# Relative attention: a sequence's outputs are stored at the end of the next sequence's first unit instead of in its second

## What was changed

The call that stores the outputs of sequence b - 1 moves in SyncE's program from the middle of unit g = 1 of sequence b to the end of unit g = 0. Nothing else is changed.

```diff
                     if unit_after(b, g, 2):
                         move_wrapped(*unit_after(b, g, 2))
-                    if g == 1 and has_previous(b):
-                        store_outputs(b - 1)
                     if unit_after(b, g, 1):
                         wait_apart(sp, s_ready, RUN * N + RUN // 2, passed)
                         load_queries(s_queries, s_queries_loaded, *unit_after(b, g, 1), 0)
                     if unit_after(b, g, 3):
                         wait_apart(sp, u_ready, UNIT * (N + 2) + UNIT // 2, passed)
                         load_queries(u_queries, u_queries_loaded, *unit_after(b, g, 3), 0)
+                    if g == 0 and has_previous(b):
+                        store_outputs(b - 1)
```

## What the kernel has to compute

```python
content_score = jnp.einsum('bhsp,bhtp->bhst', q + u, k)
pos_score = _relative_shift(jnp.einsum('bhsp,htp->bhst', q + v, pos))
score = (content_score + pos_score) / jnp.sqrt(jnp.float32(P))
weights = jax.nn.softmax(score, axis=-1)
out = jnp.einsum('bhst,bhtp->bhsp', weights, val)
out = out.transpose(0, 2, 1, 3).reshape(B, S, D)
return out @ Wo + bo
```

## The kernel as it stood

| | before |
|---|---|
| median of 3 runs | 3932.86 us |
| lowest to highest | 3915.05 to 3933.97 us |
| profiled execution: time, span | 3915.61 us, 3913.6 us |
| busy share PE, DVE, ACT, POOL | 81%, 70%, 57%, 53% |
| mean granted TensorE clock | 0.878 |

### One profiled run, no edit

One profiled execution on the slowest core, in us unless ns is written; L12 is line 12 of the kernel. 1 busy time (PEld: TensorE's weight loads), 2 busy tenths in 40 slices (PEclk: granted clock), 3 DMA queues, 4 the chain that ended last, 5 costly groups with the idle time before them and its releaser, 6 DMA issues. The chain is left out here.

```text
span 3913.6 us, 79874 instructions
## 1 busy us (share of the span) xinstructions
PE 3155.4 (81%) x22900; PEld 2562.8 (65%) x22900; DVE 2744.7 (70%) x8031; ACT 2233.3 (57%) x3242; POOL 2093.0 (53%) x2926
## 2 busy tenths in 40 slices
PE   7986789858997347898888888888888888378994
PEld 6873378757886225676676677677767676367883
DVE  7878978867776644676666667676766676477774
ACT  3433234336775126777677677677767675156773
POOL 2222111167466217676676676767667674375664
PEclk9996689968999677999899899899989899678997
DMA  9102000012686767877787787777778685312776
GB/s 386 69 10 90 0 11 0 14 40 69 196 246 208 225 211 176 194 186 190 177 193 171 174 205 169 188 184 191 185 173 201 167 194 126 115 44 87 243 244 224
DMA packets 574862, 604.57 MB, mean 154 GB/s; under 512 B 379361, under 2 KB 422385, under 8 KB 571058
## 3 DMA queue, kind: packets, MB, share of 16 engines
q0 software_dynamic: 313088, 307.66, 31.1%
q1 hardware_dynamic: 261426, 292.45, 25.3%
HBM read 186.82 MB, written 124.78 MB: 80 GB/s over the span
## 5 line engine op out<-in xcount | busy, mean ns | idle before, releaser
L1962 POOL DMA_DIRECT2D rel_score<-rel_padded x2048 | 1257.7, 623 | 592.8 <-DVE rel_neg_max L2119 544.6
L2069 ACT ACTIVATE all_x<-all_x,rel_neg_max 128x512 f32<-128x512 f32 x1024 | 739.6, 724 | 222.4 <-DVE rel_neg_max L2119 187.8
L2119 DVE CUSTOM_DVE_ANT_0 all_x<-rel_s,rel_score 128x512 f32<-128x512 f32 x1024 | 691.3, 684 | 216.2 <-PE rel_s L1995 150.7
L2125 DVE COPY all_x<-rel_tps 128x512 f32<-128x512 f32 x896 | 617.3, 689 | 273.5 <-PE rel_tps L2004 269.7
L1995 PE MATMUL rel_s<-rel_keys,rel_s_queries 128*128 128x512 f32 x1024 | 591.2, 578 | 231.4 <-DVE rel_neg_max L2119 129.1
L2063 ACT COPY rel_padded<-rel_u 128x1024 f32<-128x1024 f32 x512 | 522.4, 1020 | 367.8 <-PE rel_u L1981 361.0
L2004 PE MATMUL rel_tps<-all_ident,all_x 128*128 128x128 f32 x4096 | 571.6, 286 | 19.5 <-issue 16.1
L1995 PEld LDWEIGHTS rel_s<-rel_keys,rel_s_queries 128*128 128x128 f32 x1024 | 325.3, 318 | 374.6 <-DVE rel_neg_max L2119 265.4
L2004 PEld LDWEIGHTS rel_tps<-all_ident,all_x 128*128 128x128 f32 x4096 | 513.8, 148 | 69.9 <-issue 31.3
L1981 PE MATMUL rel_u<-rel_pos,rel_u_queries 128*128 128x512 f32 x1024 | 475.4, 467 | 68.3 <-DMA rel_u_queries<-q_scratch 50.0
L1981 PEld LDWEIGHTS rel_u<-rel_pos,rel_u_queries 128*128 128x128 f32 x1024 | 339.3, 333 | 113.9 <-issue 55.9
(11 more groups left out here) (356 smaller groups left out, 5658.0 us busy)
## 6 DMA issues: line engine op xcount, KB each, us to landing
rel_score<-rel_padded POOLq DMA_DIRECT2D x2048, 128.0 KB, 5.1
moe1a_w<-w_rows_scratch SPq DMA_DIRECT2D x78, 512.0 KB
moe1b_w<-w_rows_scratch SPq DMA_DIRECT2D x78, 512.0 KB
expert_rows_scratch<-moe0a_zeros SPq DMA_DIRECT2D x24, 1397.5 KB, 36.2
rel_padded<-rel_padded SPq DMA_DIRECT2D x64, 224.0 KB, 6.0
q_scratch<-qkv_q_parts SPq DMA_DIRECT2D x48, 256.0 KB, 2.9
k_scratch<-qkv_k_parts SPq DMA_DIRECT2D x48, 256.0 KB, 3.5
rel_u_queries<-q_scratch SPq DMA_DIRECT2D x512, 24.0 KB
```

The costliest lines, as they stand in the source:

```text
L1962: pool.dma_start(run_of(g % 2, piece), shifted_run_of(g % 2, piece))\
L2069: act.activation(rows, rows, ACT.Exp, bias=neg_max[:, s % 4 * 2 + c:s % 4 * 2 + c + 1], scale=-1.0).then_inc(p_done, 1)
L2119: dve.tensor_tensor_reduce(probs[:, r, :], s_ps[c][:], score[g % 2][:, r, 0:S], 1.0, 3.0e38, ALU.add, ALU.min, accum_out=neg_max[:, s % 4 ...
L2125: dve.tensor_copy(probs[:, 2 * (s % UNIT) + c, :], t_ps[c][:]).then_inc(t_copied[c], 1)
```

## Timing with the edit

Run time went down by 2.9%.

The kernel after the change took 3813.25 us (median of 4 runs, 3803.37 to 3824.69) against 3930.03 us before: a ratio of 0.9711 (95% interval 0.967 to 0.9752), 117 us less. The profiled execution took 3803.37 us, with a span of 3801.4 us and a mean granted clock of 0.888.

What follows compares the result with a forecast made beforehand. No attention engine is full; VectorE, TensorE and ScalarE run in lockstep, bounded by whichever is made to stand. Of 15 x 8.4 = 126 us, 0.6 was counted as gain: 3933 - 76 = 3857 us, range 3808 to 3905 us.

Steps and rivals of the forecast that it cites:

- The mechanism: In the attention, issuing the store among the first unit's query loads removes VectorE's wait in 15 sequences, 126 us at most.
- the wait was on the path: In the attention, VectorE's 117.9 us standing for the store lies on the path, as TensorE waits 119.8 us for its maxima.
- the store is in time at the new place: Store issued at about 2321 us, done at about 2327 us, 12 us before VectorE asks; SyncE should not stand for data.
- how much comes back: About 40% of the 126 us removed returns as waits for queries, since SyncE's loads are late already; 76 us stay gained.
- The term set at zero: One store issue of about half a microsecond per sequence moves within SyncE's order; no gain or cost counted for it.
- The strongest rival, SyncE's pace: SyncE's issues pace a whole sequence, nearly all the stall returns as later query loads: about 3925 us; within 0.5% given 0.10.

## Afterwards

### Why the prediction was right, and which term was mis-sized

The change moves the store of a sequence's outputs, in SyncE's order of DMA issues, from the middle of the next sequence's second unit to the end of its first. The prediction was 3857 us (3808 to 3905); 3813.25 us were measured, 117 us under the 3930.03 us of before. The mechanism was right. The size was not: a gain of 76 us was forecast, and the measured time lies only 5 us above the low end of the range.

**The main cause.** VectorE stood for this store once in each sequence, 122.5 us in 15 sequences, because it may not write the outputs' only buffer before the store has landed. With the store a unit earlier the wait is zero. This is shown by putting it back: with the early store kept, but VectorE waiting for a second store of the same bytes at the old place, the kernel took 3921.1 us against 3919.8 us before (ratio 1.0008, 0.9989 to 1.0028), and VectorE waited 130.7 us again.

**Right: the wait was on the path.** The prediction read this from TensorE's wait for VectorE's maxima, 119.8 us beside 117.9 us for the store in the same stretch. After the change that wait of TensorE is 4.4 us. Here a stall that another engine repeated in the same size was no slack.

**Right: the store is in time at the new place.** Estimated were an issue some 5 us after the data are written, and no wait of SyncE for them. In one sequence looked at it was 5.2 us, and from 1700 to 3190 us SyncE's waits name no output.

**Mis-sized: how much comes back.** The prediction counted 126 us for the wait and expected 40% of it to return as late query loads, since SyncE's loads were late already; it took the moved issue itself for nothing. TensorE's waits for score queries did rise by about the 50 us that this means, from 34.5 to 82.0 us. But only 12.7 us of idle time returned to VectorE, and the attention became 109.5 us shorter. Two kernels take this apart. With a tile of its own for the first unit's outputs, VectorE has no wait while the store keeps its old place: 3849.54 us against 3919.8 us, 70 us less (ratio 0.981, 0.9777 to 0.9844), about what the prediction gave for the whole. With that tile and the store at the new place: ratio 0.9732 (0.969 to 0.9773), as much as the change within the noise (0.9711, 0.967 to 0.9752). So the 40% came out about right for the removal of the wait alone, in part by luck, since this kernel also carries what the extra tile costs: the copies, and 72.7 us in which VectorE stood at the start of sequences with no releaser in the profile. The term set at zero, the move of one store within SyncE's order, was worth about 31 us.

**Left out: the clock.** After each of the 15 stalls TensorE came back at a granted clock of 0.50 to 0.54. From 1600 us to the end of the attention, 46 of 425 stretches of 4 us had a clock of 0.60 or less before, and 24 of 397 after the change. The prediction priced the stall without this. It may be why the longer query waits cost so little, but no run separates it.

**Why the place counts.** At the old place the store stands ahead of the query loads of the second unit, while GpSimd's moves fill the DMA engines; at the new one it falls into the pause of those moves. Busy times of the engines (PE, PEld, DVE, ACT, POOL), granted clock, DMA share and GB/s in the stretch from issue to release before:

```profile
2341.00:2347.00 6.00, 0.00 (x0) 0.00 (x0) 0.00 (x0) 0.04 (x1) 3.54 (x6) 0.90 1.04 278
```

and in the stretch of the store after:

```profile
2278.50:2281.00 2.50, 2.50 (x14) 2.15 (x13) 1.94 (x5) 1.83 (x3) 0.00 (x0) 1.00 0.38 128
```

The DMA share is 1.04 in the first and 0.38 in the second, where GpSimd (the fifth engine) is still. Over all 16 stores the median from issue to landing fell from 6.6 to 2.1 us, and the median issue from 0.978 to 0.388 us. The Trainium skill's page "DMA: Bandwidth & Descriptors" (section "Issuing engines are not separate DMA queues") says that DMAs started by the sync and gpsimd engines run on the same 16 DMA engines and interleave; the two landing times agree with that. Without VectorE's wait, the store at the old place left TensorE waiting 139.6 us for queries, at the new place 90.2 us. Of the store's bytes and its slot in SyncE's order, the slot is the likelier to set the loads back: with 240 of 256 KB moved and only 16 KB left at the old place, the time was 3839.66 us (ratio 0.9785, 0.9744 to 0.9826), near the 0.981 of the whole store there. The 16 KB took up to 1.60 us to issue, the 240 KB at the new place at most 0.38 us. It stays open in so far as that kernel has one issue more in each sequence.

**The strongest rival, SyncE's pace.** It would have given all of the gain back. The trace of before already had the number against it: SyncE stood 199 us for TensorE in the attention, more than the 118 us to be removed there, so it could follow a faster pace. After the change 43.5 us of this room are left, and TensorE's waits for score queries rose from 34.5 to 82.0 us. Yet SyncE's order is not the only limit even then: without its key loads (later units use old keys) the kernel took 3770.94 us, some 36 us less, where 90 to 140 us had been expected, and that takes their traffic away as well. What holds the attention then was not tested.

### What to carry to other kernels

A single buffer with one writer and one store should be stored as soon as its data are written, not at the next convenient point of the queue that issues it: look at when the data were ready, when the store was issued, and when the writer asked again. Before counting how much of a removed stall will come back, add up what the queue that would have to hurry itself waits for; and when a transfer is moved, read the DMA share at its old and its new place, since here its old place cost some 31 us beyond the wait for it, most likely through the loads behind it.

### What the runs showed of the hardware

The time in which SyncE issues a DMA is not a constant. The same store takes 0.39 us where the DMA share is 0.38, and up to 1.77 us at the old place. It does not go by the bytes: split in two, its 16 KB at the old place took up to 1.60 us, and its 240 KB at the new place at most 0.38 us. Four query loads of 24 KB take 1.77 us in one place and 5.32 us in another. With the key loads gone the median issue of a score query load rose from 0.696 to 1.122 us: removed issues did not simply free their time, and the rest became slower.

The stalls also cost clock. In one sequence of before, TensorE ran with a granted clock of 1.00 (2.4 GHz) up to the stall, did nothing for 7.48 us, and came back at half of it:

```profile
2335.00:2339.00 4.00, 4.00 (x50) 3.32 (x48) 3.81 (x10) 3.66 (x6) 4.00 (x7) 1.00 1.04 240
...
2348.00:2352.00 4.00, 3.66 (x11) 2.73 (x12) 2.42 (x8) 3.08 (x5) 0.00 (x0) 0.50 0.19 38
2352.00:2356.00 4.00, 4.00 (x49) 3.10 (x47) 2.97 (x8) 2.31 (x4) 0.00 (x0) 0.92 0.00 0
```

The clock is the third number from the end: 0.50 (1.2 GHz) in the four microseconds after the stall, 0.92 in the next four. It was so at all 15 stalls: 1.00 in 5 us shortly before, and 0.50 to 0.54 in the four microseconds from 1 us after VectorE was released. Over the attention its mean was 0.92 before and 0.94 after.
